# Own tiles only rounded at first, transposed later; the last steps of three passes beside the fourth pass

**Profiler page.** The page is one execution under the profiler, slowest core; times in us unless marked ns, Lnnn a source line. Parts: engine busy times, 40 slices in busy tenths (PEclk is TensorE's granted clock), DMA queues, the critical chain, the costliest instruction groups (busy, mean ns, idle before and its releaser), DMA issues.

```text
span 1720.5 us, 18947 instructions; the slowest of 8 cores (1705.7 to 1720.5 us)
## 1 busy us (share of the span) xinstructions
PE 1370.3 (80%) x6466; PEld 612.5 (36%) x6466; DVE 1021.0 (59%) x862; ACT 850.0 (49%) x736; POOL 173.0 (10%) x157
## 2 busy tenths in 40 slices
PE   0577689999999999999986677123999999999920
PEld 0333344333333333444433244122444444444410
DVE  5964562699999997333225578878633324333335
ACT  5753452688888884222115468878323233233211
POOL 0010110022222222000000000000001000010134
PEclk9788899999999999999988888555999999999965
DMA  6633963443344446573296745234845345454699
GB/s 198 228 102 116 271 233 116 135 147 147 147 147 147 147 147 195 120 150 74 62 256 149 203 146 188 98 113 158 294 155 210 147 147 199 164 200 145 186 265 286
DMA packets 92206, 289.78 MB, mean 168 GB/s; under 512 B 9040, under 2 KB 17360, under 8 KB 73232
## 3 DMA queue, kind: packets, MB, share of 16 engines
q1 hardware_dynamic: 48576, 196.17, 34.3%
q0 software_dynamic: 15088, 41.95, 10.7%
q10 hardware_dynamic: 28448, 50.46, 7.9%
HBM read 250.00 MB, written 56.62 MB: 178 GB/s over the span
## 4 chain that ended last, share of the span: by engine, by line
PE 57%; DMA 14%; DVE 11%; issue 11%; ACT 5%; ACTq 1%; SPq 0%; DVEq 0%; POOL 0%; POOLq 0%
PE pm L949 23%; PE pm L794 15%; PE pm L877 6%; DMA row<-S1sc 4%; PE pm L920 3%; PE pm L864 2%; DVE d L639 2%; DVE d L647 2%; DMA zb<-S2sc 2%; PE pm L842 2%; DMA out<-zb 2%; DMA xt<-x_sh 2%; DMA ssc<-sev 1%; PE pm L854 1%; DMA sin<-ssc 1%
## 5 line engine op out<-in xcount | busy, mean ns | idle before, releaser
L794 PE MATMUL pm<-sl,k1T 128*128 128x512 bf16 x2048 | 479.4, 391 | 30.6 <-ACT k1T L357 24.9
L949 PE MATMUL pm<-sg,k2T 128*128 128x512 bf16 x2048 | 442.2, 379 | 1.8 <-ACT k2T L464 1.8
L794 PEld LDWEIGHTS pm<-sl,k1T 128*128 128x128 bf16 x2048 | 196.7, 100 | 314.3 <-issue 107.7
L949 PEld LDWEIGHTS pm<-sg,k2T 128*128 128x128 bf16 x2048 | 200.3, 98 | 243.3 <-issue 1.9
L739 DVE TENSOR_REDUCE aw<-w2f 128x1 f32<-128x2048 f32 x64 | 145.5, 2284 | 194.7 <-DMA w2f<-w2blk 194.6
L474 ACT ACTIVATE sg<-w2f 128x2048 bf16<-128x2048 f32 x62 | 118.4, 1910 | 268.0 <-PE pm L949 259.8
L935 PE MATMUL pm<-eyeb_t,k2c 128*128 128x128 bf16 x512 | 54.7, 285 | 127.1 <-DVE k2c L733 98.6
L507 DVE TENSOR_REDUCE aw<-w1f 128x1 f32<-128x2048 f32 x64 | 144.9, 2267 | 5.2 <-DMA w1f<-w1blk 5.2
L920 PE MATMUL pm<-WoB,yfB 128*128 128x512 bf16 x512 | 121.0, 401 | 25.5 <-ACT sev L417 18.6
L298 ACT ACTIVATE sl<-w1f 128x2048 bf16<-128x2048 f32 x64 | 120.8, 1898 | 4.9 <-ACT ev L312 2.6
L877 PE MATMUL pm<-xnT_ow,WgB 128*128 128x512 bf16 x512 | 113.1, 379 | 0.0
(11 more groups left out here) (109 smaller groups left out, 1274.8 us busy)
## 6 DMA issues: line engine op xcount, KB each, us to landing
w1f<-w1blk SPq DMA_DIRECT2D x64, 1024.0 KB, 5.0
w2f<-w2blk SPq DMA_DIRECT2D x64, 1024.0 KB, 4.8
S1sc<-ev ACTq DMA_DIRECT2D x128, 256.0 KB, 2.3
row<-S1sc SPq DMA_DIRECT2D x32, 1024.0 KB, 7.5
xt<-x_sh POOLq DMA_DIRECT2D x16, 1024.0 KB, 6.8
WgB<-Wg POOLq DMA_DIRECT2D x16, 512.0 KB, 5.2
WoB<-Wo POOLq DMA_DIRECT2D x4, 2048.0 KB, 24.9
ssc<-sev ACTq DMA_DIRECT2D x32, 256.0 KB, 4.9
```

The costliest lines, as they stand in the source:

```text
L794: m = e.matmul(bank(n % 4), k1T[:, k * TOWN + t * 128:k * TOWN + (t + 1) * 128], sl[ib % 2][:, k * 512:(k + 1) * 512], start=(k == 0), sto ...
L949: m = e.matmul(bank(t), k2T[t][:, ic * 128:(ic + 1) * 128], sg2[q % 6][:, c * 512:(c + 1) * 512], start=(ic == 0), stop=(ic == 63))
```

**Timings so far.**

| what | value |
|---|---|
| time, median of 3 runs (lowest to highest) | 1730.41 us (1724.95 to 1733.17) |
| the profiled execution: time / span of its slowest core | 1722.07 us / 1720.5 us |
| busy over the span: PE, DVE, ACT, POOL | 1370.3, 1021.0, 850.0, 173.0 us |
| first product (L794), second product (L949), busy on PE | 479.4, 442.2 us |
| gates (L877) and Wo (L920), busy on PE | 113.1, 121.0 us |
| PE busy from 258 to 300 us, 600 to 860 us, 1250 to 1640 us | 42.00, 256.42, 390.00 us |
| PE busy from 1640 to 1680 us, and from 1680 us to the end | 4.74, 0.00 us |
| HBM read and written over the span | 250.00 MB, 56.62 MB |

**Task.**

```python
xn = layernorm(x)
# recurrent branch: B, C of 128 columns, a bias of 32 heads
p = xn @ Wx;  gate = sigmoid(xn @ Wg + bg)
delta = softplus(bias[..., :, None] + B[..., None, :])
h_t = exp(delta_t * A) * h_(t-1) + delta_t**2        # scan over 2048 steps
y = einsum('blhn,bln->blh', h, C)
s = ((y[..., None] + xn * Dp) * gate) @ Wo
# feed-forward branch: bit_linear(x, w, b) =
#   quant8(rms_norm(x)) @ (sign(w) * mean(abs(w))).T + b
g = silu(bit_linear(gelu(bit_linear(xn, w1, b1)), w2, b2))  # 2048 -> 8192 -> 2048
out = x + s * g
```

**Change tried.** The groups of the first product that run early become 24, from three blocks instead of two, and four sign buffers (sl) serve for it; in the early stage the own tiles are normalised and rounded, but only the rounded form is transposed. The transposes of the normalised form, own and other, come among the groups 32 to 55, the scan's units from group 61 on, and the gates behind all 128 groups, in two alternating pairs of banks. The multiplication of the scan's result with C moves from POOL to DVE. The sums of the own rows come from bn_stats on DVE, not from two passes of ACT. The absolute sums of the first 16 blocks of w1 are taken later by ACT, from a second load of each. In the second product the 16 blocks of the last pass are loaded and summed during passes 1 and 2, and loaded again for pass 3, by POOL's queue; the closing tiles 0 to 21 are put between the signs of pass 3, and the last 4 blocks of pass 3 are run tile by tile. The additions of x move from POOL to DVE, the final stores from ACT's queue to SP's; the closing tiles have 6 buffers instead of 8, and the signs of w2 4 instead of 6. The diff, cut:

```diff
-    EARLY = [[], [(0, 0), (0, 1)], [(0, 2)], [(0, 3), (1, 0)], [(0, 4), (1, 1), (1, 2)],
-             [(0, 5), (1, 3), (1, 4)], [(0, 6), (1, 5), (1, 6)], [(0, 7), (1, 7)]]
-    GROUPS = [g for tile in EARLY for g in tile] + [(ib, t) for ib in range(2, 16) for t in range(8)]
+    EARLY = [[(0, 0)], [(0, 1)], [(1, 0), (1, 1), (0, 2)], [(1, 2), (0, 3), (1, 3)],
+             [(2, 0), (2, 1), (0, 4), (1, 4)], [(2, 2), (2, 3), (0, 5), (1, 5)],
+             [(2, 4), (2, 5), (0, 6), (1, 6)], [(2, 6), (0, 7), (1, 7), (2, 7)]]
+    NE = sum(len(tile) for tile in EARLY)
+    GROUPS = [g for tile in EARLY for g in tile] + [(ib, t) for ib in range(3, 16) for t in range(8)]
...
     def early_groups(L):
@@ -61,19 +63,75 @@
         return range(first, first + len(EARLY[L]))
-    def other_tile(n):
...
-        return 8 + (n - 16) // 2 if 16 <= n < 32 and n % 2 == 0 else None
+    def sign_of(n):
+        return 4 * (n // 8 + 1) + (n % 8) // 2 if n % 2 == 0 and n // 8 < 15 else None
...
-    def gate_of(n):
-        return n - 107 if 107 <= n < 123 else None
+        return n - U0 if U0 <= n < U0 + 64 else None
+    def weigh_of(n):
+        return (n - U0 - 4) // 2 if n >= U0 + 4 and (n - U0) % 2 == 0 else None
+    def ysum_of(n):
+        return (n - U0 - 6) // 2 if n >= U0 + 6 and (n - U0) % 2 == 0 else None
+    ORDER1 = [(q, True, False) for q in range(16)]
+    for n in range(NE, 128):
+        if sign_of(n) is not None:
+            ORDER1.append((sign_of(n), True, True))
+        if resum_of(n) is not None:
+            ORDER1.append((resum_of(n), False, False))
+    SIGNS1 = [sum(sg for _, sg, _ in ORDER1[:i + 1]) for i in range(len(ORDER1))]
+    SUMS1 = [sum(sm for _, _, sm in ORDER1[:i + 1]) for i in range(len(ORDER1))]
+    RESUMS1 = [sum(not sg for _, sg, _ in ORDER1[:i + 1]) for i in range(len(ORDER1))]
+    PLACE1 = {q: i for i, (q, sg, _) in enumerate(ORDER1) if sg}
+    REPLACE1 = {q: i for i, (q, sg, _) in enumerate(ORDER1) if not sg}
...
+    ORDER2 = []
+    for q in range(64):
+        ORDER2.append((q, True, q < 48))
+        if 16 <= q < 48 and q % 2:
+            ORDER2.append((48 + (q - 16) // 2, False, True))
+    SIGNS2 = [sum(s for _, s, _ in ORDER2[:i + 1]) for i in range(len(ORDER2))]
...
-        sg2 = [sb(f"sg2_{i}", (94 + 4 * i) * KB, 2048, BF16) for i in range(6)]
-        b2B = sb("b2B_t", 118 * KB, D, F32)
+        w2f = [sb(f"w2f{i}", (6 + 8 * i) * KB, 2048, F32) for i in range(3)]
+        sg2 = [sb(f"sg2_{i}", at * KB, 2048, BF16) for i, at in enumerate((30, 34, 102, 106))]
...
+            e.wait_ge(f1_done, 128)
+            for i in range(4):
+                e.wait_ge(s1_out[i], 16 * 32)
...
+            def final_loads(v):
+                db, t = v // 8, v % 8
+                if v in (8, 16):
+                    e.wait_ge(fz_done, v)
+                    b2_load(db + 1)
+                if v == 0:
+                    for i in range(8):
+                        e.wait_ge(S2_out[i], 16 * 3)
+                if db < 3:
+                    if v >= 6:
+                        e.wait_ge(o_out[v % 6], 16 * (v // 6))
+                    e.dma_start(out=zb[v % 6][:], in_=S2_hbm[v]).then_inc(z_in[v % 6], 16)
+                    if v >= 4:
+                        e.wait_ge(ms_done, v - 3)
+                elif v == 24:
+                    e.wait_ge(sgn2, 64)
+                e.dma_start(out=s_place(v)[:], in_=s_hbm[v]).then_inc(s_ready(v)[0], 16)
+                if 4 <= v < 24:
+                    e.wait_ge(ax_done, v - 3)
+                if v == 28:
+                    e.wait_ge(ax_done, 24)
+                e.dma_start(out=x_place(v)[:],
+                            in_=x_hbm[TOWN + t * 128:TOWN + (t + 1) * 128, db * 512:(db + 1) * 512]
+                            ).then_inc(x_ready(v)[0], 16)
+            def store_out(v):
+                e.wait_ge(ax_done, v + 1)
+                e.dma_start(out=out_hbm[(v % 8) * 128:(v % 8 + 1) * 128, (v // 8) * 512:(v // 8 + 1) * 512],
+                            in_=zb[v % 6][:]).then_inc(o_out[v % 6], 16)
+            for i in range(PLACE2[48]):
+                if i >= 3:
...
-            for b in range(8):
-                e.wait_ge(o_out[b], 16 * 4)
+                final_loads(v)
+                if v >= 3:
+                    store_out(v - 3)
+            for v in range(29, 32):
+                store_out(v)
...
+            def resum(q):
+                i = REPLACE1[q]
+                e.wait_ge(*w1_ready(i))
+                e.activation(out=w1f[i % 3][:], in_=w1f[i % 3][:], func=AF.Abs,
+                             accum_out=aw1[:, q:q + 1]).then_inc(resum1, 1)
...
+                    sign1(sign_of(n))
+                if resum_of(n) is not None:
+                    resum(resum_of(n))
+                if turn_of(n) is not None:
+                    evict_xn(turn_of(n))
                 evict1(n)
+            for c in range(16):
+                e.wait_ge(pg_done, c + 1)
+                if c >= 1:
+                    e.wait_ge(yf_done, c)
+                e.activation(out=gt[:], in_=gate_banks(c), func=AF.Sigmoid, bias=bgc[:, c:c + 1]).then_inc(gt_done, 1)
...
+                    e.activation(out=sg2[q % 4][:], in_=w2f[i % 3][:], func=AF.Sign).then_inc(sgn2, 1)
+                    if q >= 53:
+                        for v in (2 * (q - 53), 2 * (q - 53) + 1):
+                            silu(v)
                 if db < 3:
...
+            def moments(L):
                 o = 24 * (L % 2)
-                e.wait_ge(x_in[L % 2], 16 * (L // 2 + 1))
-                e.reduce_max(out=ls[:, o + 2:o + 3], in_=xt[L % 2][:], axis=AX.X).then_inc(mm_done, 1)
-                e.tensor_reduce(out=ls[:, o + 3:o + 4], in_=xt[L % 2][:], axis=AX.X, op=ALU.min).then_inc(mm_done, 1)
...
+            def weigh(h):
+                e.wait_ge(sc_done, 2 * h + 2)
+                if h == 0:
+                    e.wait_ge(C_set, 2)
+                d = d_t[(2 * h + 1) % 6]
+                e.tensor_mul(d[:], d[:], Cfm[:]).then_inc(yp_done, 1)
...
-            for q in range(64):
+            def group2(q, t):
                 db, g = q // 16, q % 16
+                if q == 0:
+                    e.wait_ge(tev_done, 64)
+                    e.wait_ge(sev_done, 32)
+                elif g == 0:
+                    e.wait_ge((ev2_dve, ev2_act)[t % 2], 4 * (db - 1) + t // 2 + 1)
+                for c in range(4):
+                    ic = 4 * g + c
+                    m = e.matmul(bank(t), k2T[t][:, ic * 128:(ic + 1) * 128], sg2[q % 4][:, c * 512:(c + 1) * 512],
+                                 start=(ic == 0), stop=(ic == 63))
+                m.then_inc(f2_done, 1)
+            for q in range(60):
                 e.wait_ge(sgn2, q + 1)
                 for t in range(8):
-                    if q == 0:
-                        e.wait_ge(tev_done, 64)
-                        e.wait_ge(sev_done, 32)
-                    elif g == 0:
-                        e.wait_ge((ev2_dve, ev2_act)[t % 2], 4 * (db - 1) + t // 2 + 1)
-                    for c in range(4):
-                        ic = 4 * g + c
-                        m = e.matmul(bank(t), k2T[t][:, ic * 128:(ic + 1) * 128], sg2[q % 6][:, c * 512:(c + 1) * 512],
-                                     start=(ic == 0), stop=(ic == 63))
...
+            def w2_load(i):
+                e.wait_ge(sgn2, SIGNS2[i - 3])
+                e.wait_ge(abs2, SUMS2[i - 3])
+                e.dma_start(out=w2f[i % 3][:], in_=w2_hbm[ORDER2[i][0]]).then_inc(w2p_in[i % 3], 16)
...
+                w2_load(PLACE2[q])
+            e.wait_ge(al2_v, 1)
...
```

More of the change, by code:

```diff
@@ L61, in early_groups, with resum_of, own_turn, other_factors_of @@
         return range(first, first + len(EARLY[L]))
-    def other_tile(n):
-        return 8 + (n - 16) // 2 if 16 <= n < 32 and n % 2 == 0 else None
+    def sign_of(n):
+        return 4 * (n // 8 + 1) + (n % 8) // 2 if n % 2 == 0 and n // 8 < 15 else None
+    def resum_of(n):
+        return (n - 65) // 4 if n >= 65 and n % 4 == 1 else None
+    def own_turn(n):
+        return n - 32 if 32 <= n < 40 else None
+    def other_factors_of(n):
+        if n in (32, 36):
+            return 8 + (n - 32) // 4
+        return 10 + (n - 44) // 2 if 44 <= n < 56 and n % 2 == 0 else None
@@ L68, in proj_step, with other_turn, turn_of @@
+    def other_turn(n):
+        return 8 + (n - 41) // 2 if 41 <= n < 56 and n % 2 else None
+    def turn_of(n):
+        return own_turn(n) if own_turn(n) is not None else other_turn(n)
     def proj_step(n):
-        return n - 33 if 33 <= n < 37 else None
+        return n - 56 if 56 <= n < 60 else None
+    U0 = 61
     def unit_of(n):
-        return n - 38 if 38 <= n < 38 + 64 else None
-    def gate_of(n):
-        return n - 107 if 107 <= n < 123 else None
+        return n - U0 if U0 <= n < U0 + 64 else None
@@ L78, in build_program, with sums_upto, f2_tile_end @@
+    SUMS2 = [sum(a for _, _, a in ORDER2[:i + 1]) for i in range(len(ORDER2))]
```

(138 more changed lines are left out.)

431 lines of the change are left out of this document (183 added, 248 removed).

**After the run.** Change in run time: -4.3%.

The changed kernel takes 1655.4 us (median of 4 runs, 1648.59 to 1661.16), the kernel before 1730.41 (1724.95 to 1733.17). Runs in which the cores of one die went at a lower granted clock and took longer are left out of every median and ratio here. The ratio is 0.957 with a 95% interval of 0.9515 to 0.9625: faster by 4.3%, where 1612 us had been forecast. The profiled execution took 1657.18 us, its slowest core 1655.6, against 1722.07 and 1720.5 before. The mean over the eight cores fell from 1712.2 to 1645.8 us; these 66 us are what the two traces can explain. The profiled execution of the kernel before was itself 8 us shorter than the median of its runs, which is most of the difference between these 66 us and the 75 us of the medians.

The account below looks back on a forecast made before the run. TensorE was taken to bound the kernel from about 300 to 860 us and in the four last passes. Savings of 50 + 0 + 33 + 37 = 120 us gave 1612 us, 8 times in 10 between 1575 and 1652.

Parts of the forecast that it names:

- the start: Slices 0 to 301 us: less vector work per own tile, 24 groups done by 135 us, TensorE's idle time halved, 50 us saved.
- the scan's units: Scan stretch with DVE full: multiplication with C adds about 1.2 us for two units, the scan speeds up, sum 0.
- the first rows: After the last group: a store and a load, 19 and 21 us, leave the chain behind the gates, 33 us saved.
- the closing: End, from about 1645 us: 30 MB of closing traffic moved beside pass 3, bandwidth bound, 37 us saved, not 75.
- the gates: Gates moved behind the groups of the first product: claimed to cost TensorE the same as among them.
- the third term: After the last group: store and load of the first rows are over behind the gates when needed, 33 us saved.
- The rival: Scan's units, start and closing: DVE does not regain the scan, 40 us; kernel takes 1745 us; chance of slower 0.03.

**Why the prediction was too low.**

The prediction said 1612 us (1575 to 1652): 120 us off, as 50 for the start, 0 for the scan's units, 33 for the first rows and 37 for the closing. (120 from the 1730.4 us of the kernel before is 1610; the 2 us change nothing.) The medians differ by 75 us, and 66 of them are in the traces of the mean core: 37 at the start, 12 in the units, 16 lost in the gates, 15.5 at the rows and 18 at the closing.

The main cause of what was measured: the work of VectorE for each own tile set the pace of the start. With that work made shorter, 24 instead of 16 groups of the first product run there, and TensorE came to the scan's units with 37 us less for the same work. With two absolute sums given back to VectorE for each tile, the units began 29.6 us later and the kernel took 1682.3 us, though 16 MB less was loaded.

The direction was right, and so was every place where time was to be gained. What failed is in four steps, of about equal size. The start was to lose half of TensorE's idle time and lost a quarter. The gates were put at no cost and cost 16 us. The wait for the first rows was sized at 33 us and only 15.5 of it were there to save. The closing was sized at 37 us and gave 18. The gates are the step where a mechanism was missing; in the other three it was right and the size was off.

The start, predicted 50 us, measured 37. "That halves the idle time" did not come: up to the first unit TensorE idled 98.5 us before and 72.1 after, 26 us less. The other 11 us are busy time that the same matmuls did not take, at a mean granted clock of 0.96 instead of 0.89, and the prediction had no such term; without this luck the miss had been 24 us. The pace of one tile was sized nearly rightly: 13 us predicted, and six intervals of one kind of reduction are between 12.4 and 15.7 us, 14.0 on the mean. But the first interval is 31.8 us: TensorE could not transpose the first tile before 25.24 us, ScalarE's copies of it came behind four waits for weights, the first group ran from 38.5 us, and VectorE, which has to copy that group out before it ends the second tile, idled 19.3 us. The 24th group was copied out at 153 us, not 135. Later, between 237 and 297 us, the changed kernel turns the other tiles one by one, in a chain of a load of x (7.2 us, median) and its statistics (2.5 us), and TensorE was busy for only 31 of the 42 us from 258 to 300, where the kernel before was busy for all 42. How the 24 missing us divide between these was not tried.

The units, predicted 0, measured a gain of 12. It was argued that the multiplication with C on VectorE and the scan freed of POOL cancel out. The scan fell from 3553 to 2296 ns, 1257, and the multiplication takes 1213, so they do cancel. In the middle of the stretch (400 to 465 us) a pair of units takes 10.60 instead of 10.82 us, which gives 6 or 7 of the 12 us; the rest was not followed up.

The gates, predicted to cost the same behind the groups as among them, cost 16 us more. The loads that the third term moved to an earlier time were not charged to the stretch they moved into. b1 and the first rows, 8 MB in one burst, take the DMA engines from the gates' weights: these landed 13.1 us after their issue, and 6.2 with the burst held until the gates were done. On the mean core the gates idled 10.1 us for weights (13.6 on the slowest), against 1.3 with the burst held until then and 4.9 with it held until the eighth gate. With it held until all were done, the gates took 11.6 us less. The remaining 4 or 5 of the 16 us were not traced.

The rows, predicted 33 us, measured 15.5. The load of the first rows left the chain, as predicted. Hiding it behind the gates is worth 34.8 us in the kernel as it now is: so much longer did the stretch behind the gates become with the loads held until then. But the kernel before did not pay it in full. The prediction took the chain's store at 860.64 us for the end of the first product, which ran until 873.8 us; the first row loads were issued at 855.1 us, 19 us ahead of that end, and went under it. The chain of waits had left TensorE before its work was done.

The closing, predicted 37 us, measured 18. The mechanism, bandwidth, is right in the main: with 7.3 MB of x left out the last stretch took 20.6 us less, and with 6.8 MB of w2 left out 15.4. The size was wrong. The prediction had 43 MB at 280 to 310 GB/s, 145 us; it was 47.9 MB, with the last stores of the sums, from 1480 us to the end, at 272 GB/s, 176 us. In the last four slices of the changed kernel it was 256 to 292 GB/s, never 310. And the terms of the change that are not overlap were left out: fewer buffers for signs and tiles, one queue. With all closing steps put behind the last pass the kernel took 1695.3 us and the stretch from the second product to the end 539.0 us, against 518.5 before the change and 500.7 with it. The overlap gives 38 us, and 20 of them pay for a second product and closing that are slower by themselves. That waiting closing tiles hold up signs was foreseen; on the slowest core it is one wait of 32 us, for the last of four signs that the tile-by-tile end of the pass asks for together.

The rival, a kernel that loses on the whole because VectorE does not get the scan's time back, did not come about: it got all of it. The range of 1575 to 1652 missed the median of 1655.4 by 3 us; the terms were added at their likeliest sizes, with no term for what the changes do to each other. Two sizes that nobody foresaw, the clock and the units, 23 us together, held the miss down.

**What to carry to other kernels.**

When a load is moved to an earlier time, charge it to the stretch that it moves into: find there the stream with the fewest buffers ahead, here weights of 0.5 MB, three of them, and give the burst a place behind it or cut it in pieces. Size a wait that is to vanish from the end of the work that precedes it, read on the engine itself, and not from the chain of waits. When the start of a kernel is made denser, read idle time and granted clock apart: here they gave 26 and 11 us. An overlap that has to be paid for with fewer buffers is two changes: run it once with the overlap taken out, and the price of the buffers is seen by itself.

**What the runs showed of the hardware.**

A scan of VectorE (128 x 1024, f32) with a multiplication of POOL that began 0.9 us ahead of it was stretched by nearly all that was left of that multiplication. The timeline of the kernel before:

```profile
638.52 2.37 POOL L998 TENSOR_TENSOR d<-d,Cfm 128x1024 f32<-128x1024 f32 x1 [8.45 <-DVE d L647]
639.41 3.63 DVE L647 TENSOR_TENSOR_SCAN d<-a,d 128x1024 f32<-128x1024 f32 x1
```

POOL ends at 640.89, and 2.15 us later the scan ends, about its length alone (2.30 us). The Trainium skill, page "SBUF — State Buffer", section "SBUF: two separate sides", says that VectorE and GpSimd share a pair of ports under an exclusive lock, held for a whole instruction, where the other side waits rather than gets a share; among the pairs that it names is a VectorE instruction with two inputs in SBUF beside a GpSimd instruction that reads SBUF, as here. The numbers agree with it: 3.63 us is the rest of POOL's instruction (1.48) and 2.15. POOL's multiplication took 2.42 us and VectorE's own takes 1.21; the scan gave back 1.26, so moving it cost no time on VectorE.
